# Cross attention in two stages: inputs sent a second time already turned, rows in pieces of 128/128/64, and the hidden rows halved out of their bank

## The chip, the cores and the metric

The kernel runs on one core of a Trainium2 chip. The metric is the device time of one execution in microseconds. The kernel before has a median of 288.2 us over three runs, from 284.4 to 289.52.

## The reference

For each of 16 sequences of 128 tokens, `x` is 128 x 320 and the context is 128 x 192, of which the last 4 tokens ("ca") are kept apart and the first 124 are the keys. There are 8 heads of 40 channels.

```python
query, keyt, valt = x @ Wq, enc @ Wk, enc @ Wv
hs      = mha(query, keyt, valt)                         # token attention, 124 keys
ca_q1   = einsum('btc,th->bch', ca, Wq_ca)[:, indices]   # 128 of 192 channels
ca_hs1  = mha(ca_q1, x, x)                               # channel attention
ca_hs2  = mha(ca_hs1 @ Wq, ca @ Wk_ca, ca @ Wv_ca)       # 4 keys
out     = (hs + ca_hs2) @ Wout + b_out + x
```

`mha` scales by 1/sqrt(40), takes the softmax over the keys and weighs the values. Inputs and output are fp32.

## The kernel before, in words

**Pairs.** The 16 sequences go through in 8 pairs. A prologue prepares the weights and the first pair. Then `pairs` runs one body for each pair: `first`, six times `mid` (a loop of two bodies, taken three times) and `last`. After them comes a short epilogue. The body of pair p holds four units (channel attention of its two sequences, `PV0` and `PV1`, then token attention, `PV2` and `PV3`). It also holds the front of pair p+1 (projections) and the end of pair p-1 (the output projection `out0`, `out1`). Every engine has its own instruction list, written by hand, and semaphores join them.

**Halves.** Most projections are made in the format fp32r, with each operand split in a high and a low half. `three` (L1035) multiplies high by high, high by low and low by high, so each group of rows costs three matmuls. `x` has 320 rows of channels in three chunks of 120 (L20 to L23, `KC`, `NC`), the last mostly padding: 9 matmuls for a product. The context has 192 rows in two chunks of 96: 6 matmuls.

**Turning.** `x`, the context and the hidden rows `hs` come with tokens on the partitions and are needed with channels there. TensorE turns them with an identity matrix (`turn`), ScalarE copies them from their bank (`front`, `turn_out`), and the halves are made behind that. GpSimd makes those of the next pair's context and `x` (`split_front`, L430 and the lines behind it, through `split_r`, L426 and L428). VectorE makes those of `hs` (`split_hidden`, L868 and the copy in front of it at L669).

**Two rings of banks.** `RING_A` and `RING_D` name the pieces that pass through two PSUM banks each, in order. A piece may be filled when the piece two places ahead of it in its ring has been drained (`fill_a`, `fill_d`). ScalarE drains ring A, VectorE drains ring D. Here `hsT0` and `hsT1` (turned hidden rows) are in ring A.

**The chain at the start of a pair.** Channel attention does not subtract its maxima from scores in place. VectorE takes the maxima of a unit (`maxima`, L772), splits them in three bf16 parts with four small instructions on eight columns (`split_max`, lines L669, L786, L669, L791), TensorE turns them (`turn_stack`), VectorE copies them in place (`place`, four copies at L669), and only then TensorE makes the scores again (`scores_turned`, L1206). For unit 1 this whole chain runs in the first 8 us of a pair. On TensorE `turn_stack(at, 1)` stands behind the first three matmuls of `out0` (in `add_hidden`).

**The rest.** `norm` (L817 to L830) divides by the softmax sums. `add_bias` on GpSimd adds `b_out` to `x` (L459), and `finish` (L880) adds that to the projection. `stack_ca` (L696 to L712) is a chain of nine VectorE instructions in the prologue that splits the ca channels; the turning of the first stack (`CA0`) waits for it. SyncE issues the loads and stores, ScalarE the load of `Wq`. Of the constants, `T` is 4, `HT` is 32, `KEYS` 124, `QW` 352.

Of the kernel before, what the change touches and what calls it, by code (L numbers as in the profile page):

```python
# [6 lines left out]
F32R = mybir.dt.float32r  # L26
# [16 lines left out]
CC = CAD // 2  # L43
HT = HEADS * T

# [9 lines left out]
MAX_COL = T * len(M_PART)  # L55

# [50 lines left out]


# [18 lines left out]
RING_A = Ring(["xT01", "xT2", "WcaT", "caQ", "caT", "WqT0", "WqT1", "QM", "WqT2", "MT", "ctxT",  # L127
               "k2T", "QT01", "G0", "V0", "G2", "V1", "XG"],
              of_a(0, 1), of_a(1, 1), of_a(1, 0), ["hsT0", "hsT1", "P3T"])
# [4 lines left out]
def attention(nc, x, ctx, Wq, Wk, Wv, Wq_ca, Wk_ca, Wv_ca, Wout, b_out, out):  # L134
    with ExitStack() as stack:
# [10 lines left out]
        wq = sb("wq", [KC, NC, QW])  # L146
        wk = sb("wk", [CC, 2, QW])
        wv = sb("wv", [CC, 2, HID])
        wk_ca = sb("wk_ca", [CC, 2, PAD])
        wv_ca = sb("wv_ca", [CC, 2, PAD])  # L150
        wout = sb("wout", [KC, NC, HID])
        wq_ca = sb("wq_ca", [T, PAD])

        wq_r = [sb(f"wq_r{i}", [KC, NC, QW], F32R) for i in range(2)]
        wk_r = [sb(f"wk_r{i}", [CC, 2, QW], F32R) for i in range(2)]
        wv_r = [sb(f"wv_r{i}", [CC, 2, HID], F32R) for i in range(2)]
        wout_r = [sb(f"wout_r{i}", [KC, NC, HID], F32R) for i in range(2)]
        bias = sb("bias", [128, HID])
# [3 lines left out]
        zeros = sb("zeros", [128, 2 * 2 * S])  # L162
        hmask = sb("hmask", [KC, NC, HEADS, T])

        ca_all = sb("ca_all", [B * T, CAD])
        ca_sel = sb("ca_sel", [B * T, S])
        caT = sb("caT", [CC, 2, B * T])
# [8 lines left out]
        wca_t = sb("wca_t", [KC, NC, T])  # L176
# [8 lines left out]
        x_sb = sb("x_sb", [S, 2, 2, PAD])  # L185
        ctx_sb = sb("ctx_sb", [S, 2, 2, CAD])
        xb = sb("xb", [S, 2, 2, HID])
        xT = sb("xT", [KC, NC, 2 * S])
# [115 lines left out]
        def _(sp):  # L304
# [33 lines left out]
            def body(at):  # L338
# [4 lines left out]
                if loads:  # L343
                    ahead = fixed(at.lin(2, 4))
                    x_used = fixed(RING_D.no(at, "PV1")[0] + 1)
# [1075 lines left out]
```

## Time and profile before

| what | us |
|---|---|
| median of three runs | 288.2 |
| the profiled execution | 289.45 |
| its span, first to last instruction | 287.7 |
| TensorE busy in it | 250.6 |
| VectorE busy in it | 227.9 |
| ScalarE busy in it | 115.2 |
| GpSimd busy in it | 89.9 |

All durations of single instructions come from that one execution. Its time is 1.75 us more than its span (what lies around the instructions) and 1.25 us more than the median. Times in a timeline count from the start of the span. Ends of TensorE matmuls are modelled, so the distance between two starts says more than a duration.

### The profile page before, as it was taken

How to read it: one execution, taken by the hardware profiler on the slowest of the kernel's cores; microseconds unless marked ns; L12 is line 12 of the kernel's file. 1: busy time of each engine (PE TensorE's matmuls, PEld its weight loads, DVE VectorE, ACT ScalarE, POOL GpSimd, SP SyncE). 2: the span in 40 equal slices, each digit the busy share in tenths (PEclk: the TensorE clock that was granted, in tenths of full speed). 3: DMA queues.
4: the chain of work that ended last, by engine and by line, in shares of the span. 5: the costliest groups of instructions: out<-in, count | busy, mean ns of one | idle time of the engine just before them, and what ended most of it. 6: DMA issues, size and time to landing. Idle time of an engine off the chain costs nothing.

```text
span 287.7 us, 6051 instructions
## 1 busy us (share of the span) xinstructions
PE 250.6 (87%) x1930; PEld 232.5 (81%) x1945; DVE 227.9 (79%) x565; ACT 115.2 (40%) x420; POOL 89.9 (31%) x156
## 2 busy tenths in 40 slices
PE   3418996999969999799979997999799979998985
PEld 2317985798958999699969996999799978997883
DVE  3996499677885797969897789787978797887684
ACT  4113551415325165335424542453363345253541
POOL 5791009120071403531362217220832064300000
PEclk9999998899997999999999999999999999999999
DMA  7900000022960300030003000300021001000101
GB/s 195 231 0 0 2 1 1 2 73 46 209 113 25 97 2 0 25 98 2 0 23 96 0 0 0 107 12 0 0 61 57 0 0 46 0 0 0 48 0 47
DMA packets 10741, 11.65 MB, mean 40 GB/s; under 512 B 930, under 2 KB 10726, under 8 KB 10726
## 3 DMA queue, kind: packets, MB, share of 16 engines
q1 hardware_dynamic: 10367, 11.05, 14.4%
q10 hardware_dynamic: 359, 0.41, 0.5%
q8 instruction: 8, 0.13, 0.2%
q14 instruction: 7, 0.06, 0.1%
HBM read 6.21 MB, written 2.62 MB: 31 GB/s over the span
## 4 chain that ended last, share of the span: by engine, by line
PE 65%; DVE 22%; issue 9%; DMA 2%; ACT 1%; DVEq 1%; SPq 0%
PE bank_a L1038 14%; PE bank_d L1038 9%; PE bank_d L1246 9%; PE scores L1218 9%; PE bank_d L1243 5%; PE turned L1033 5%; DVE ca_less L669 3%; PE bank_a L1147 3%; DVE neg_max L772 3%; PE bank_d L1099 2%; DVE ca_stack L669 2%; DVE hsT_r L669 2%; PE turned L1206 2%; PE bank_a L1033 2%; PE scores L1190 2%
## 5 line engine op out<-in xcount | busy, mean ns | idle before, releaser
L596 ACT ACTIVATE probs<-scores,neg_max 128x124 f32<-128x124 f32 x128 | 44.5, 377 | 14.0 <-DVE neg_max L772 14.0
L772 DVE TENSOR_REDUCE neg_max<-scores 128x4 f32<-128x512 f32 (+1 forms) x64 | 41.4, 675 | 3.8 <-PE scores L1218 1.7
L426 POOL TENSOR_TENSOR ctxT_r<-ctxT,zeros 96x512 fp32r<-96x512 f32 x7 | 8.9, 1267 | 87.1 <-ACT ctxT L504 87.1
L1038 PE MATMUL bank_a<-xT_r,wq_r 120*120 120x256 f32 (+1 forms) x216 | 32.2, 304 | 3.9 <-DVE wq_r L906 3.9
L1038 PEld LDWEIGHTS bank_a<-xT_r,wq_r 120*120 120x120 f32 (+1 forms) x216 | 28.9, 196 | 4.4 <-DVE wq_r L906 4.2
L1246 PE MATMUL bank_d<-v_sb,probsT 124*128 124x40 f32 x256 | 30.7, 278 | 0.1
L1246 PEld LDWEIGHTS bank_d<-v_sb,probsT 124*128 124x128 f32 x256 | 30.4, 192 | 0.3 <-issue 0.3
L1243 PEld LDWEIGHTS bank_d<-xg,probsT 128*128 128x128 f32 x256 | 30.2, 192 | 0.3 <-issue 0.2
L585 ACT ACTIVATE probsT<-turned 128x512 f32<-128x512 f32 x32 | 17.3, 594 | 32.3 <-remote 28.9
L1243 PE MATMUL bank_d<-xg,probsT 128*128 128x33 f32 x256 | 30.0, 272 | 0.0
L596 ACT ACTIVATION_READ_ACCUMULATOR probs<-scores,neg_max 128x1 f32 x128 | 28.3, 221 | 0.0
L1038 PE MATMUL bank_d<-wout_r,hsT_r 120*128 120x320 f32 x144 | 25.9, 318 | 0.2 <-DVE hsT_r L868 0.2
L1218 PE MATMUL scores<-k_blocks,qT 120*128 120x372 f32 (+2 forms) x96 | 24.4, 392 | 0.0
L752 DVE TENSOR_SCALAR k_blocks<-bank_d,hmask 120x248 f32<-120x248 f32 x48 | 19.1, 467 | 6.5 <-PE bank_d L1038 6.3
L1038 PEld LDWEIGHTS bank_d<-wout_r,hsT_r 120*128 120x128 f32 x144 | 21.7, 189 | 0.9 <-DVE hsT_r L868 0.6
L669 DVE COPY probsT<-turned 124x512 f32<-124x512 f32 x32 | 20.5, 683 | 1.7 <-PE turned L1033 1.7
L459 POOL TENSOR_TENSOR xb<-x_sb,bias 128x320 f32<-128x320 f32 x16 | 13.7, 875 | 25.0 <-DVE out_sb L880 25.0
L1218 PEld LDWEIGHTS scores<-k_blocks,qT 120*128 120x128 f32 x96 | 16.3, 204 | 6.1 <-issue 1.6
L1038 PE MATMUL bank_d<-ctxT_r,wk_r 96*120 96x248 f32 (+1 forms) x144 | 20.4, 288 | 0.6 <-DVE g_blocks L942 0.3
L1038 PEld LDWEIGHTS bank_d<-ctxT_r,wk_r 96*120 96x120 f32 (+1 forms) x144 | 18.3, 185 | 1.0 <-DVE g_blocks L942 0.6
L669 DVE COPY ca_less<-scores 32x128 bf16<-32x128 bf16 x64 | 14.0, 219 | 5.8 <-PE scores L1033 5.2
L1033 PE MATMUL turned<-ident,probs 128*124 128x128 f32 x128 | 17.1, 275 | 0.7 <-ACT probs L596 0.7
(151 smaller groups left out, 477.9 us busy)
## 6 DMA issues: line engine op xcount, KB each, us to landing
x_sb<-in_x SPq DMA_DIRECT2D x8, 320.0 KB, 3.1
vw_stack<-vw_part SPq DMA_DIRECT2D x16, 160.0 KB, 3.7
out<-out_sb SPq DMA_DIRECT2D x16, 160.0 KB, 1.8
ctx_sb<-in_ctx SPq DMA_DIRECT2D x8, 192.0 KB, 3.1
wq<-in_L_xattn_Wq ACTq DMA_DIRECT2D x1, 300.0 KB, 3.9
wout<-in_L_xattn_Wout SPq DMA_DIRECT2D x1, 300.0 KB, 7.5
wk<-in_L_xattn_Wk SPq DMA_DIRECT2D x1, 240.0 KB, 5.3
wv<-in_L_xattn_Wv SPq DMA_DIRECT2D x1, 240.0 KB, 5.7
```

Source lines behind the costliest of these rows:

```text
L426: gp.tensor_tensor(parts[0], src, zeros[0:rows, 0:n], ALU.add).then_inc(done, 1)
L459: gp.tensor_tensor(xb[:, par, b, :], x_sb[:, par, b, 0:HID], bias[:, :], ALU.add).then_inc(xb_made, 1)
L585: nc.scalar.activation(probsT[:, 4 * half:4 * half + 4, :], turned[half].rearrange("k (h q) -> k h q", h=4), ACT.Exp) \
L596: last = nc.scalar.activation(probs[:, h, 0:keys], scores[half][:, k * keys:(k + 1) * keys], ACT.Exp, bias=neg_max[:, h:h + 1], accum_out= ...
L669: return v.tensor_copy(dst, src)
L752: ins = v.tensor_scalar(k_blocks[:, c, j], src[0:KC, c * 2 * KEYS:(c + 1) * 2 * KEYS] .rearrange("p (b k) -> p b k", b=2), hmask[:, 0, j, ...
L772: v.tensor_reduce(neg_max[:, 4 * half:4 * half + 4], scores[half][:, 0:4 * keys].rearrange("q (h k) -> q h k", h=4), AX.X, ALU.max, negate ...
L1033: return nc.tensor.transpose(dst, src, (ident if eye is None else eye)[0:rows, 0:rows])
L1038: ins = mm(dst, stationary(a), moving(b), start=first and i == 0, stop=last and i == 2)
L1218: last = mm(scores[half][:, col:col + width], qT[0:rows, at.par, c, tok], keys[:, j:j + heads, b, :], start=True, stop=True)
L1243: last = mm(dst[:, h * (HT + 1):(h + 1) * (HT + 1)], probsT[:, h, :], xg[:, b, h, :], start=True, stop=True)
L1246: last = mm(dst[:, h * D:(h + 1) * D], probsT[0:keys, h, :], v_sb[0:keys, at.par, b, h * D:(h + 1) * D], start=True, stop=True)
```

## The change

- **Sent turned.** The host sends `x` three times (as it is, turned in chunks of 128, turned in chunks of 120) and the context once, turned. `Wq` turned, the ca columns, the picked ca channels and the masks come ready made as well. The turning of `x`, the context, `Wq` and ca on TensorE and the ScalarE copies behind it are gone, and with them 18 entries of ring A in the prologue become 9 and 12 in a middle body become 7.
- **128/128/64.** 320 rows now make two chunks of 128 and one of 64. The host writes those 64 rows twice, in the upper and in the lower half of the third chunk. The weight's third chunk holds its high half above and its low half below, so one pass makes two products: `X_PASSES` has 8 matmuls in the place of 9, `C_PASSES` 5 in the place of 6.
- **hs.** Columns 256 to 319 of `hs` are written a second time (384 columns in all) by GpSimd, one instruction for each sequence behind `norm(2)` and `norm(3)`. The turned rows go through ring D. ScalarE copies the high half from the bank, and VectorE makes the low half from the same bank. VectorE's copy of the high half is gone.
- **Bias.** `b_out` is a row of `wout_heads` that meets a row of ones in `v2_blocks`. GpSimd's `add_bias` is gone, and `finish` adds `x` itself.
- **Weights.** ScalarE makes the high halves of `wk`, `wv` and `wout`, GpSimd the low ones.

```diff
@@ rings
+X_PASSES = [(0, 0, 0), (3, 0, 0), (0, 1, 0), (1, 0, 1), (4, 0, 1), (1, 1, 1), (2, 0, 2), (2, 1, 2)]
+C_PASSES = [(0, 0, 0), (2, 0, 0), (0, 1, 0), (1, 0, 1), (1, 1, 1)]
...
 def of_a(end, front):
-    return (end * ["P3T"] + front * ["ctxT"] + end * ["hsT0", "hsT1"]
-            + front * ["xT01", "xT2", "QM", "MT", "XG", "QT01", "V0", "V1"])
+    return end * ["P3T"] + front * ["QM", "MT", "XG", "QT01", "V0", "V1"]
 def of_d(late, end, front):
-    return (["PV0"] + late * LATE_D[0] + end * ["out0"]
+    return (end * ["hsT0", "hsT1"] + ["PV0"] + late * LATE_D[0] + end * ["out0"]
@@ sync: first loads
+            load_xT(0)
+            sp.dma_start(caQ[:, :], ca_picked).then_inc(loaded_ca, 16)
+            load_ctx(0)
+            sp.dma_start(caT[:], ca_cols).then_inc(loaded_caT, 16)
+            sp.dma_start(wk[:, :, 0:HID], Wk).then_inc(loaded_wk, 16)
+            sp.dma_start(wv[:], Wv).then_inc(loaded_wv, 16)
+            load_xh(0)
+            for w2, w2_sb in ((Wk_ca, wk_ca), (Wv_ca, wv_ca)):
+                sp.dma_start(w2_sb[:], w2).then_inc(loaded_wca, 16)
...
@@ sync: in a body
+                    for b in range(2):
+                        sp.wait_ge(d_drained, out_made[b])
+                        store(b, before[b])
+                    if more:
+                        load_x(row, 1 - at.par)
+                if more and ahead:
+                    sp.wait_ge(x_split, split)
+                    load_xT(pair)
+                    sp.wait_ge(ctx_split, split)
+                    load_ctx(pair)
+                    sp.wait_ge(a_filled, xg_made)
+                    load_xh(pair)
@@ gpsimd
             def split_front(at):
-                pool.wait_ge(a_drained, RING_A.no(at, "ctxT")[0] + 1)
+                pool.wait_ge(a_filled, RING_A.ago(at, "V1") + 1)
+                pool.wait_ge(loaded_ctx, at.lin(16, 32))
                 split_r(ctxT[:].rearrange("p c n -> p (c n)"),
                         [t[:].rearrange("p c n -> p (c n)") for t in ctxT_r], at.lin(2, 2), ctx_split)
-                for i, (piece, c) in enumerate((("xT01", slice(0, 2)), ("xT2", slice(2, 3)))):
-                    pool.wait_ge(a_drained, RING_A.no(at, piece)[0] + 1)
...
+                pool.wait_ge(loaded_xT, at.lin(16, 32))
+                split_r(xT[:].rearrange("p c n -> p (c n)"),
+                        [t[:].rearrange("p c n -> p (c n)") for t in xT_r], at.lin(2, 2), x_split)
...
+            def body(at):
+                if at.kind != "last":
+                    split_front(at)
+                    stack_m(at)
                 for b in range(2):
+                    pool.wait_ge(d_drained, RING_D.no(at, f"PV{2 + b}")[0] + 1)
+                    gp.tensor_tensor(hs[:, b, HID:], hs[:, b, HID - 64:HID], zeros[:, 0:64], ALU.add) \
+                        .then_inc(hs_twice, 1)
@@ scalar
+            def high_hidden(at, b):
+                n, bank = RING_D.no(at, f"hsT{b}")
+                act.wait_ge(d_filled, n + 1)
+                copy(hsT_r[0][:, b], bank_d[bank][:, 0:XC * S].rearrange("p (c n) -> p c n", c=XC)) \
+                    .then_inc(hs_high, 1)
@@ vector
-            def split_hidden(at, b):
-                base = 4 * (PAIRS - 1) if at == "epilogue" else at.lin(4, -4)
-                dve.wait_ge(a_drained, RING_A.no(at, f"hsT{b}")[0] + 1)
-                copy(hsT_r[0][:, b], hsT[:, b]).then_inc(hs_split, 1)
-                dve.wait_ge(hs_split, base + (2 * b + 1))
-                v.tensor_tensor(hsT_r[1][:, b], hsT[:, b], hsT_r[0][:, b], ALU.subtract) \
-                    .then_inc(hs_split, 1)
+            def low_hidden(at, b):
+                src = piece(at, f"hsT{b}")[:, 0:XC * S].rearrange("p (c n) -> p c n", c=XC)
+                dve.wait_ge(hs_high, at.lin(2, b - 1))
+                v.tensor_tensor(hsT_r[1][:, b], src, hsT_r[0][:, b], ALU.subtract) \
+                    .then_inc(d_drained, 1)
...
                 maxima(unit(at, 1), S)
                 if not first:
-                    split_hidden(at, 0)
+                    low_hidden(at, 0)
                 split_max(at, 1)
+                if not first:
+                    low_hidden(at, 1)
                 if more:
                     norm(at, 0)
...
-                    split_hidden(at, 1)
@@ tensor
             def add_hidden(at, b, dst, first, last):
...
+                    got_d(at, f"hsT{b}")
+                pe.wait_ge(w_parts, 6)
+                for i, (w, half, c) in enumerate(X_PASSES):
+                    ins = mm(dst[:, 0:HID], hsT_r[half][:, b, c, :], wout_r[:, w, :],
+                             start=first and i == 0, stop=last and i == len(X_PASSES) - 1)
+                    if b == 0 and i == 2 and at != "epilogue":
+                        turn_stack(at, 1)
...
                 if not first:
                     turn_probs3(at)
-                if more and not first:
-                    front(at, "ctxT")
                 scores_turned(at, 0)
                 channel_scores(unit(at, 1), at, 1)
...
-                    turn_hidden(at, "hsT0", 2, prev)
-                    turn_hidden(at, "hsT1", 3, prev)
+                    turn_hidden(at, 0)
+                    turn_hidden(at, 1)
```

VectorE at the start of a middle body, from the maxima of unit 1 on (`ISA` and `REGISTER_ALU` rows only work out semaphore values). Before:

```order
L772 TENSOR_REDUCE neg_max<-scores 128x4 [waits scored]
L865 ISA
L669 CAST hsT_r<-hsT 120x384 [waits a_drained]
L867 REGISTER_ALU
L868 TENSOR_TENSOR hsT_r<-hsT,hsT_r 120x384 [waits hs_split]
L783 ISA
L669 ISA [waits maxed]
L669 COPY ca_stack<-neg_max 128x2x4
```

And after the change, from the same place:

```order
L755 TENSOR_REDUCE neg_max<-scores 128x4 [waits scored]
L647 ISA
L848 ISA [waits d_filled]
L849 TENSOR_TENSOR hsT_r<-bank_d,hsT_r 128x384 [waits hs_high]
L766 ISA
L643 ISA [waits maxed]
L643 COPY ca_stack<-neg_max 128x2x4
```

In front of `split_max` the pair of `hsT_r` instructions that read SBUF alone has become one that reads the bank.

VectorE behind the last instruction of `split_max` in the same body. Before:

```order
L791 TENSOR_TENSOR ca_stack<-max_rest,ca_stack 128x2x4
L673 ISA
L817 RECIPROCAL recip<-bank_d 128x8 [waits d_filled]
L819 TENSOR_TENSOR by_head<-bank_d,recip 128x256 [waits inverted]
L823 TENSOR_REDUCE scores<-by_head 128x32 [waits d_drained]
L796 REGISTER_ALU
L669 COPY ca_less<-scores 32x128 [waits stack_turned]
```

And after the change:

```order
L774 TENSOR_TENSOR ca_stack<-max_rest,ca_stack 128x2x4
L647 REGISTER_ALU
L848 REGISTER_ALU [waits d_filled]
L849 TENSOR_TENSOR hsT_r<-bank_d,hsT_r 128x384 [waits hs_high]
L647 REGISTER_ALU
L800 RECIPROCAL recip<-bank_d 128x8 [waits d_filled]
L802 TENSOR_TENSOR by_head<-bank_d,recip 128x256 [waits inverted]
L806 TENSOR_REDUCE scores<-by_head 128x32 [waits d_drained]
L779 REGISTER_ALU
L643 COPY ca_less<-scores 32x128 [waits stack_turned]
```

The halving of `hsT1` has moved from behind `finish(0)` to a place between `split_max` and `norm(0)`, ahead of `place`. Since `hsT1` is two places ahead of `out0` in ring D, TensorE may fill `out0` only behind it.

GpSimd from the start of a middle body. Before, with each step waiting for a drained piece of ring A:

```order
L426 TENSOR_TENSOR ctxT_r<-ctxT,zeros 96x512 [waits a_drained]
L427 ISA
L428 TENSOR_TENSOR ctxT_r<-ctxT,ctxT_r 96x512 [waits ctx_split]
L436 REGISTER_ALU
L426 TENSOR_TENSOR xT_r<-xT,zeros 120x512 [waits a_drained]
```

And after the change, from the last instruction of the body ahead (in the unrolled place between the two bodies of the loop):

```order
L489 TENSOR_TENSOR hs<-hs,zeros 128x64 [waits d_drained]
L445 REGISTER_ALU
L446 REGISTER_ALU [waits a_filled]
L439 TENSOR_TENSOR ctxT_r<-ctxT,zeros 128x512 [waits loaded_ctx]
L440 REGISTER_ALU
L441 TENSOR_TENSOR ctxT_r<-ctxT,ctxT_r 128x512 [waits ctx_split]
L439 TENSOR_TENSOR xT_r<-xT,zeros 128x768 [waits loaded_xT]
L441 TENSOR_TENSOR xT_r<-xT,xT_r 128x768 [waits x_split]
```

The last `hs` instruction waits for `norm(3)` of the body ahead. Behind it nothing of the new body's TensorE or ScalarE work is waited for any more, and the six instructions of before on 512, 512 and 256 columns have become four on 512 and 768.

## Rows read from the trace of the kernel before

**Rows 1.** The page, part 2: GB/s moved, in 40 slices of 7.2 us.

```profile
GB/s 195 231 0 0 2 1 1 2 73 46 209 113 25 97 2 0 25 98 2 0 23 96 0 0 0 107 12 0 0 61 57 0 0 46 0 0 0 48 0 47
```

**Rows 2.** Stretches: length, busy PE, PEld, DVE, ACT, POOL, granted clock, DMA share, GB/s.

```profile
78.20:86.20 8.00, 5.40 (x47) 4.94 (x47) 6.83 (x15) 2.93 (x7) 6.01 (x6) 1.00 0.73 125
86.20:89.60 3.40, 3.16 (x12) 2.63 (x12) 2.43 (x7) 1.08 (x2) 0.47 (x1) 0.50 0.16 53
119.30:149.20 29.90, 28.19 (x230) 26.52 (x231) 24.82 (x65) 12.97 (x50) 10.43 (x18) 1.00 0.09 30
```

**Rows 3.** Timeline, middle pair: start us, us, instruction, idle ahead and its releaser.

```profile
88.20 0.63 PE L1206 MATMUL turned<-ca_less,m_rows 128*128 128x512 bf16 x1 [0.24 <-issue]
...
140.82 0.38 PE L1206 MATMUL turned<-ca_less,m_rows 128*128 128x512 bf16 x1
140.88 0.49 DVE L830 TENSOR_TENSOR hs<-bank_d,recip 128x320 f32<-128x320 f32 x1
...
141.46 1.29 DVE L772 TENSOR_REDUCE neg_max<-scores 128x4 f32<-128x512 f32 x2
...
142.78 1.45 POOL L428 TENSOR_TENSOR ctxT_r<-ctxT,ctxT_r 96x512 fp32r<-96x512 f32 x1
143.13 1.51 DVE L868 TENSOR_TENSOR hsT_r<-hsT,hsT_r 120x384 fp32r<-120x384 f32 x1
...
145.19 1.26 POOL L426 TENSOR_TENSOR xT_r<-xT,zeros 120x512 fp32r<-120x512 f32 x1 [0.97 <-ACT xT L504]
145.42 1.08 DVE L791 TENSOR_TENSOR ca_stack<-max_rest,ca_stack 128x8 f32 x1
...
146.65 0.23 PE L1033 MATMUL scores<-ident,ca_stack 128*128 128x128 bf16 x1 [1.24 <-DVE ca_stack L791]
...
148.83 0.38 PE L1206 MATMUL turned<-ca_less,m_rows 128*128 128x512 bf16 x1 [0.34 <-DVE ca_less L669]
```

**Rows 4.** Timeline of the first pair, GpSimd and VectorE, 43 to 47 us.

```profile
43.03 1.27 POOL L426 TENSOR_TENSOR ctxT_r<-ctxT,zeros 96x512 fp32r<-96x512 f32 x1 [20.29 <-ACT ctxT L504]
43.23 1.10 DVE L669 CAST ca_stack<-neg_max 128x8 bf16<-128x8 f32 x1
...
44.37 0.17 DVE L786 TENSOR_TENSOR max_rest<-neg_max,ca_stack 128x8 f32<-128x8 f32 x1
...
44.58 2.36 DVE L669 CAST ca_stack<-max_rest 128x8 bf16<-128x8 f32 x1
...
45.64 1.26 POOL L426 TENSOR_TENSOR xT_r<-xT,zeros 120x512 fp32r<-120x512 f32 x1
46.98 0.19 DVE L791 TENSOR_TENSOR ca_stack<-max_rest,ca_stack 128x8 bf16<-128x8 f32 x1
```

**Rows 5.** The chain in order of time, 150 to 170 us: start, us, what.

```profile
151.05 1.32 PE bank_d L1038 x9
...
160.64 2.17 PE bank_a L1038 x18
...
166.17 1.81 PE bank_a L1038 x12
```

**Rows 6.** Groups of instructions by shape: busy us, mean ns of one.

```profile
L880 DVE TENSOR_TENSOR out_sb<-bank_d,xb 128x320 f32<-128x320 f32 x16 | 7.8, 491 | 4.8 <-PE bank_d L1038 4.6
...
L426 POOL TENSOR_TENSOR xT_r<-xT,zeros 120x256 fp32r<-120x256 f32 x7 | 5.1, 732 | 0.0
...
L415 POOL TENSOR_TENSOR m_parts<-m,zeros 128x64 bf16<-128x64 f32 x7 | 2.2, 318 | 32.2 <-ACT m L504 32.2
```

**Rows 7.** Timeline of the prologue, the chain of `stack_ca`.

```profile
12.88 2.26 PE L1038 MATMUL bank_a<-xT_r,wq_r 120*112 120x256 f32 x9 [3.85 <-DVE wq_r L906]
...
16.06 2.80 DVE L712 COPY ca_stack<-ca_parts 128x256 bf16<-128x256 bf16 x2
...
21.12 1.83 DVE L712 COPY ca_stack<-ca_parts 128x256 bf16<-128x256 bf16 x3
...
23.01 1.03 PE L1033 MATMUL bank_d<-ident,ca_stack 128*128 128x128 bf16 x8 [7.27 <-DVE ca_stack L712]
```

More of the change, by code:

```diff
@@ L338, in body @@
             def body(at):
-                loads = at.kind != "last" and not (at.a == 0 and at.b + 2 >= PAIRS)
-                if at.kind != "first":
+                more, ahead = at.kind != "last", at.a != 0 or at.b + 2 < PAIRS
+                first = at.kind == "first"
+                if not first:
                     before = [fixed(at.lin(2, b - 2)) for b in range(2)]
                     out_made = [fixed(RING_D.no(at, f"out{b}")[0] + 1) for b in range(2)]
-                if loads:
-                    ahead = fixed(at.lin(2, 4))
-                    x_used = fixed(RING_D.no(at, "PV1")[0] + 1)
-                if at.kind != "first":
+                    if more:
+                        row = fixed(at.lin(2, 2))
+                if more and ahead:
+                    pair = fixed(at.lin(1, 2))
+                    split = fixed(at.lin(2, 4))
+                    xg_made = fixed(RING_A.no(at, "XG")[0] + 1)
+                if not first:
                     for b in range(2):
@@ L599, in exps @@
                     last.then_inc(exped, 1)
-            for name in ("WcaT", "caQ", "caT", "WqT0", "WqT1"):
-                setup(name)
             front("prologue", "QM")
-            setup("WqT2")
+            act.wait_ge(loaded_wv, 16)
+            high_weight(wv, wv_r, CP - 1)
             front("prologue", "MT")
-            src = piece("prologue", "ctxT")[0:CC, :].rearrange("p (c n) -> p c n", c=2)
-            copy(ctxT_r[0][:], src).then_inc(ctx_split, 1)
-            copy(ctxT[:], src).then_inc(a_drained, 1)
             setup("k2T")
@@ L658, in _ @@
             pairs(act, body)
-            turn_out("epilogue", "hsT0", hsT[:, 0])
-            turn_out("epilogue", "hsT1", hsT[:, 1])
+            for b in range(2):
+                act.wait_ge(last_turned, b + 1)
+                copy(hsT_r[0][:, b], scores[b][:, 0:XC * S].rearrange("p (c n) -> p c n", c=XC)) \
+                    .then_inc(hs_high, 1)
             copy_probs3("epilogue")
@@ L1033, in turn, with passes @@
                 return nc.tensor.transpose(dst, src, (ident if eye is None else eye)[0:rows, 0:rows])
-            def three(dst, stationary, moving, first=True, last=True):
-                for i, (a, b) in enumerate(((0, 0), (0, 1), (1, 0))):
-                    ins = mm(dst, stationary(a), moving(b), start=first and i == 0,
-                             stop=last and i == 2)
+            def passes(dst, steps, stationary, moving, first=True, last=True):
+                for i, (w, half, c) in enumerate(steps):
+                    ins = mm(dst, stationary(w, half, c), moving(w, half, c),
+                             start=first and i == 0, stop=last and i == len(steps) - 1)
                 return ins
@@ L1115, in front @@
                 par = 0 if at == "prologue" else 1 - at.par
-                seen = 16 if at == "prologue" else at.next().half(16, 16)
                 split = (lambda per: per) if at == "prologue" else (lambda per: at.lin(per, 2 * per))
@@ L1307, in _ @@
             front("prologue", "MT")
-            front("prologue", "ctxT")
             setup("k2T")
             front("prologue", "QT01")
+            pe.wait_ge(made, 6)
             front("prologue", "MsT")
@@ L1392, in _ @@
             add_hidden("epilogue", 0, dst, True, False)
-            turn_hidden("epilogue", "hsT1", 3, RING_D.no("epilogue", "out0")[0] - 1)
+            turn_last(1)
             turn_probs3("epilogue")
```

532 lines of the change are left out of this document (240 added, 292 removed).

## The prediction

> **What bounds the kernel now.** I read the table of slices first [rows 1]: loads run at 195 and 231 GB/s in the first two slices and hardly later, so they can bound the prologue alone. The stretches come next [rows 2]. A middle pair (119.3 to 149.2) has TensorE busy 28.2 of 29.9 us. So work taken from TensorE counts, except where another engine ends a wait, and that is in a pair's first 8 us, where a chain stands. The timeline of one such pair [rows 3] shows it: `scores_turned(0)` starts at 140.82, `norm(3)` ends at 141.37, the maxima of unit 1 at 142.75, `split_max` at 146.50, TensorE turns at 146.65 after 1.24 us idle, and `scores_turned(1)` starts at 148.83. That is 8.0 us from one to the other, and VectorE sets it. The remaining 21.9 us up to the next `scores_turned(0)` (29.9 less 8.0) belong to TensorE.
>
> In that chain an instruction on eight columns, the last of `split_max`, takes 1.08 us at 145.42, and the subtraction at 143.13 takes 1.51. Both end just behind a GpSimd instruction (145.19 + 1.26 = 146.45; 142.78 + 1.45 = 144.23, and then 0.4 of its own). The first pair shows the pattern whole [rows 4]. The first step waits at 43.23 for GpSimd's instruction (43.03 + 1.27), the second passes in 0.17 as GpSimd starts its next, the third waits 2.36 us through two GpSimd instructions that stand back to back (the second starts at 45.64), and the fourth takes 0.19. So VectorE instructions with SBUF on both sides wait for GpSimd, and where GpSimd does not wait for its own result between two instructions VectorE does not get in. `split_max` took 3.9 us there (43.23 to 47.17), against 0.85 for four undisturbed steps of 0.17 to 0.19 with their gaps.
>
> The Trainium skill, SBUF — State Buffer, section "SBUF: two separate sides", gives this a rule: the port pair that VectorE and GpSimd share is an exclusive lock, held for the whole instruction, against VectorE instructions with two SBUF inputs or in a two-port mode; the loser blocks. The trace agrees for the subtractions, and for the eight-column copy of 2.36 us as well. By that page one would count the new halving, which reads its bank, as free of the lock.
>
> **The change, part by part.** Prices are from the profiled execution, 289.45 us.
>
> 1. *TensorE in the long part of a middle pair.* `out1` has one matmul less (1.32/9 = 0.15 us), the projections of `x` three less (2.17/18 = 0.12 each, 0.36), the late key projection two less (0.12 each, 0.24), the values two less (1.81/12 = 0.15, 0.30) [rows 5]. That is 1.05 us. The values stand behind the last maxima of the pair, where VectorE is nearly level with TensorE, so I count half of them: **0.9 us a pair**, bounds 0.75 and 1.05. Six pairs: -5.4. The turning of `ctxT` and `x` lay in the first 8 us, where TensorE idles anyway: nothing beyond the idle.
>
> 2. *The start of a middle pair.* Count t from `scores_turned(0)`. What goes on VectorE is the copy of the high half and the blocked subtraction, 143.13 + 1.51 - 142.75 = 1.9 us behind the maxima [rows 3]. In its place `low_hidden(0)` reads 384 columns out of the bank: 0.49 for 320 [rows 6] makes 0.56. So `split_max` could start at t = 1.93 + 0.56 = 2.5 in the place of 3.7. But GpSimd no longer waits for ScalarE's copies. It does the doubled columns behind `norm(3)` (t = 0.55, start 0.65, 0.32 us by the 64-column row in [rows 6]), then the context's high half (1.27), from t = 2.35 its low half (to 3.65), then at once `x`'s high half on 768 columns and its low half. 256 columns cost 0.73 and 512 cost 1.26 [rows 3, 6], so 768 cost 1.79: to 5.4, and 5.5 to 7.3. By the pattern of [rows 4], the first step of `split_max`, ready at 2.5, meets the low half of the context and waits through `x`'s high half to 5.4; the second passes; the third waits to 7.3; the fourth ends at 7.5. Then `low_hidden(1)`, 0.56, moved here from behind `finish(0)`. From the end of `split_max` to `scores_turned(1)` it took 148.83 - 146.50 = 2.3 us. Sum: 7.5 + 0.56 + 2.3 = **10.4 in the place of 8.0, +2.4 us**. TensorE's side agrees: `out0` waits for `hsT1` at 8.1, then needs 0.23 for the first product and 3 x 0.15 before `turn_stack`, about 8.9; that is the moment at which VectorE is through `norm(0)` and wants to place. The wait holds on TensorE the rest of `out0`, `KT2` and both scores behind it, and ScalarE's exponentials wait for these. Bounds: -1.8 if nothing is blocked (2.5 + 0.85 + 0.56 + 2.3 = 6.2) and +3.2 if it also pays half of the 1.7 us below. Five pairs have a start of 8.0; the first middle pair already took 10.0 (78.2 to 88.20, [rows 2, 3]), so it loses 0.4. Together +12.4.
>
> 3. *Prologue.* `CA0` starts at 23.01, released by `stack_ca`, which itself starts behind the splits of `Wq` at 12.8 (the wait that ends at 12.88) and takes 10.1 us, because GpSimd splits weights beside it: two copies 2.80, but three later ones 1.83, 0.6 each [rows 7]. Undisturbed it is some 3.5 us (five at 0.6, four short). Now nothing is turned first, `Wq`'s extra columns go through in the same splits, and GpSimd has only low halves. VectorE waits for about 1.3 MB of loads (turned `x`, `Wq`, the context and the masks, by their shapes), which at the mean of 213 GB/s of the first two slices [rows 1] take 6.1 us, so they are in at about 7; its four splits take 3.8, so `stack_ca` starts at 10.8; with 1.7 us of blocking it ends at 16: 7 us earlier. The turning of the context and six matmuls in the first projections save another 1.5. **-8.5**, bounds -3.5 (the blocking stays as it was) and -11.
>
> 4. *First pair.* The `xT` turns go, but ScalarE's new copy of `wout` stands ahead of the exponentials of unit 0, and GpSimd starts its splits behind the low halves of `wout`, about 4 us into the pair, where `KT2` waits for them. I take 0.9 of the tail as in 1 and 0.8 of the 3.9 us in `split_max`: **-1.7**, bounds -3.5 and +0.5.
>
> 5. *Last pair and epilogue.* No splits beside it. `low_hidden` twice (1.12) and 0.67 on TensorE now precede `turn_stack` where a copy and a subtraction (0.36 + 0.56) did: +0.9. The last `hsT` loses VectorE's copy, -0.3; the doubled columns lie beside `out0`. **+0.6**, bounds 0 and +1.5.
>
> Bias and `add_bias`: 0. GpSimd idles there now; `finish` costs what it did. More loads: 0 in the pairs, where the DMA share is 0.09 [rows 2]; in the prologue they are in 3.
>
> Sum: -5.4 + 12.4 - 8.5 - 1.7 + 0.6 = **-2.6 us**, 286.85 in the place of 289.45. The median of before is 288.2, so the same ratio (0.991) gives **285.6 us**.
>
> **Rivals.**
>
> *The first step meets the other GpSimd instruction.* Ready at 2.5 against a boundary at 2.35 is near. If GpSimd is 0.2 later, the step waits for the context's high half alone, the second passes, the third waits for both behind it to 5.4 + 0.2, and the start takes 5.7 + 0.56 + 2.3 = 8.5: 1.9 less in five pairs. Time 276.2. If this holds in every second pair only (one of the two bodies follows the loop's branch), about 281.
>
> *No blocking at all*, -1.8 in place of +2.4 for five pairs and 2 less for the first: -25.6, time 262.7. For it speaks that the halves of `hs` now come from the bank; against it 1.08 us for eight columns in the steady pair [rows 3].
>
> *The clock drops in each pair: slower.* In 78.2 to 86.2 TensorE was busy 5.4 of 8 us, and behind that the granted clock was 0.50 for 3.4 us (1.2 GHz in the place of 2.4) [rows 2]. `PV0` may now start only behind `low_hidden(0)`, at 2.6, and I put its 16 products at 1.8 us. So TensorE would be idle from t = 4.4 to 8.2 in one piece. Its work up to `scores_turned(1)` is 8.0 less the idle of 1.24 and 0.34, less ten turns at some 0.11: 5.3 of 10.4. If that costs the clock each time, the price is at most half of 3.4, 1.7 us, for five pairs: +8.5 us, time 294.1, 2% above; it decides from a fall of the clock in at least four of the five pairs. For it: more idle than in the stretch that lost the clock. Against it: part of the slow matmuls would run while VectorE places. At 1.3 us each it is 292.1. The Trainium skill, TensorE: Matmul & The Clock Gate, section "HAM oscillation — how this bites in real kernels", warns of idle gaps on TensorE that recur; the trace shows one such gap with its price.
>
> *The prologue isn't shorter.* With -3.5 in the place of -8.5, time 290.6.
>
> **Chances.** Blocked starts as summed, 0.36; the nearer boundary in all or half of the pairs, 0.27; no blocking, 0.09; clock drops, 0.21; prologue, 0.07. A difference of 2% is about what a measurement of this kernel can tell from no change: 282.4 and 294.0. Faster by over that: 0.09, most of the 0.27 (0.22), and 0.09 of the first case with a prologue at its bound, 0.40. Slower: 0.17 of the clock case and 0.02, 0.19. Within: 0.41. Range 269 to 295: it holds all but the case without blocking and the tail of the clock case. The likeliest alone, by its bounds, is 281 to 290.
>
> **What would show it.** In a middle pair of the profile after: distance between the two `scores_turned` near 10.4 (8.5 and 6.2 by the rivals); two of the four steps of `split_max` above 1.5 us; an idle of TensorE ahead of `out0` of over 3 us; pairs of 31.4 us; four GpSimd splits without a gap behind `norm(3)`; `CA0` near 16. The forecast is wrong if the steps of `split_max` stay at 0.2 us, or if `CA0` is still behind 20.

## The result and the profile after

The changed kernel takes **301.94 us** (median of 10 runs, 301.0 to 304.27), and the kernel before took 290.21 us on the same chip (10 runs, 284.4 to 293.68). The ratio is 1.053, with a 95% interval of 1.0455 to 1.0604: about 5% slower. It is higher than 301.94/290.21 = 1.040 because it compares only the fast runs of both kernels, those near the fastest of their own, and all the ratios below are made so. The forecast was 285.6 us, and 301.94 lies outside its range of 269 to 295.

The page of the kernel after: span, busy time, the granted clock in 40 slices of 7.6 us, and two groups of instructions.

```profile
span 302.1 us, 5632 instructions
...
PE 246.9 (82%) x1762; PEld 224.6 (74%) x1770; DVE 223.8 (74%) x547; ACT 105.2 (35%) x392; POOL 71.1 (24%) x128
...
PEclk9999959999599977999599977999599877997999
...
L1177 PE MATMUL bank_d<-xg,probsT 128*128 128x33 f32 x256 | 30.7, 275 | 7.4 <-DVE hsT_r L849 6.1
...
L1215 PE MATMUL bank_d<-vw_stack,probs3T 128*128 (+1 forms) x16 | 8.2, 521 | 22.7 <-DVE hsT_r L849 22.2
```

The clock line dips at equal distances, once a pair. The last group is `out0`'s first product: TensorE stood idle ahead of it for 22.7 us, of which 22.2 waited for a low half of the hidden states. I cut both traces at `scores_turned(0)` of each pair:

| us | before | after | difference | forecast |
|---|---|---|---|---|
| up to the first pair | 40.9 | 32.9 | -8.0 | -8.5 |
| first pair | 37.3 | 36.8 | -0.5 | -1.7 |
| first middle pair | 32.6 | 33.8 | +1.2 | -0.5 |
| each of five middle pairs | 30.0 | 34.1 | +4.1 | +1.5 |
| last pair and end | 27.0 | 28.2 | +1.2 | +0.6 |

With unrounded cuts the six middle pairs are 21.7 us longer, where +7.0 was forecast. The traces differ by +14.4 us where -2.6 was forecast, and 14.7 of these 17.0 us lie in the middle pairs.

The timeline of a middle pair after, VectorE, GpSimd and TensorE (start us, us, instruction, idle ahead and its releaser); it answers to [rows 3].

```profile
137.57 0.38 PE L1140 MATMUL turned<-ca_less,m_rows 128*128 128x512 bf16 x1 [0.42 <-DVE ca_less L643]
...
138.71 1.26 POOL L439 TENSOR_TENSOR ctxT_r<-ctxT,zeros 128x512 fp32r<-128x512 f32 x1 [0.19 <-issue]
...
139.42 0.55 DVE L849 TENSOR_TENSOR hsT_r<-bank_d,hsT_r 128x384 fp32r<-128x384 f32 x1
139.88 0.17 DVE L643 CAST ca_stack<-neg_max 128x8 f32 x1
140.05 1.27 POOL L441 TENSOR_TENSOR ctxT_r<-ctxT,ctxT_r 128x512 fp32r<-128x512 f32 x1
140.09 1.25 DVE L769 TENSOR_TENSOR max_rest<-neg_max,ca_stack 128x8 f32<-128x8 f32 x1
...
140.12 1.97 PE L1177 MATMUL bank_d<-xg,probsT 128*128 128x33 f32 x16 [1.01 <-DVE hsT_r L849]
141.28 1.80 POOL L439 TENSOR_TENSOR xT_r<-xT,zeros 128x768 fp32r<-128x768 f32 x1
141.49 1.62 DVE L643 CAST ca_stack<-max_rest 128x8 f32 x1
143.15 1.80 POOL L441 TENSOR_TENSOR xT_r<-xT,xT_r 128x768 fp32r<-128x768 f32 x1
143.26 1.75 DVE L774 TENSOR_TENSOR ca_stack<-max_rest,ca_stack 128x8 f32 x1
144.91 0.54 DVE L849 TENSOR_TENSOR hsT_r<-bank_d,hsT_r 128x384 fp32r<-128x384 f32 x1
...
145.79 0.63 PE L1215 MATMUL bank_d<-vw_stack,probs3T 128*128 x1 [3.70 <-DVE hsT_r L849]
...
149.63 1.08 PE L1140 MATMUL turned<-ca_less,m_rows 128*128 128x512 bf16 x2
```

Four GpSimd instructions stand one behind the other from 138.71 to 144.95, and three of the four steps of `split_max` end within 0.1 us of the end of one. Counted from `scores_turned(0)`, the last step ends at t = 7.44 (7.5 was forecast), TensorE's idle piece is 142.09 to 145.79, t = 4.5 to 8.2, as the rival of the clock had it. But `scores_turned(1)` comes at t = 12.1 and not at 10.4. The same pair in stretches shows why (columns as in [rows 2]):

```profile
137.57:143.90 6.33, 3.51 (x31) 2.97 (x30) 5.85 (x8) 1.87 (x5) 5.36 (x5) 1.00 0.00 0
143.90:150.70 6.80, 4.91 (x18) 4.24 (x19) 4.90 (x12) 0.38 (x1) 1.06 (x1) 0.50 0.01 5
150.70:171.70 21.00, 20.20 (x165) 19.11 (x165) 15.86 (x45) 9.51 (x43) 2.47 (x10) 1.00 0.25 78
```

TensorE was busy 3.51 of the first 6.33 us, and behind that the granted clock is 0.50, the level of 1.2 GHz, for 6.8 us. The trace has such a piece of 6.8 us in each middle pair, at 75.6, 109.8, 143.9, 178.0, 212.2 and 246.3, and one more of 3.4 us at 239.5; before, one of 3.4 us stood in all of them together, at 86.2 [rows 2]. Only one execution of the kernel before was traced, with a mean granted clock of 0.988; in those run beside the experiments it was 0.957 to 0.994, so some of them lost more of it, and no trace shows where.

The prologue answers to [rows 7]:

```profile
8.10 0.26 DVE L658 TENSOR_TENSOR wq<-wca_t,masks 128x96 f32<-128x96 f32 x1 [5.49 <-DMA wca_t<-in_Wq_ca]
...
12.20 1.14 DVE L692 COPY ca_stack<-ca_parts 128x256 bf16<-128x256 bf16 x2
...
13.59 1.22 DVE L692 COPY ca_stack<-ca_parts 128x256 bf16<-128x256 bf16 x3
...
14.87 1.03 PE L999 MATMUL bank_d<-ident,ca_stack 128*128 128x128 bf16 x8 [1.13 <-DVE ca_stack L692]
```

The last load is in at 8.10 (I had put 7), but nothing is held, and `CA0` starts at 14.87 (16 forecast, 23.01 before).

### The profile page after: what moved, and what is told of

It reads as the page before. It is cut to its first block, busy times and chain, and to the rows that moved or that the text cites. A ratio compares the mean times of both kernels' runs of the same rounds, so it can differ in the third digit from the quotient of the medians.

```text
span 302.1 us, 5632 instructions
## 1 busy us (share of the span) xinstructions
PE 246.9 (82%) x1762; PEld 224.6 (74%) x1770; DVE 223.8 (74%) x547; ACT 105.2 (35%) x392; POOL 71.1 (24%) x128
## 4 chain that ended last, share of the span: by engine, by line
PE 70%; DVE 18%; issue 5%; DMA 2%; POOL 2%; ACT 1%; DVEq 1%; ACTq 0%; POOLq 0%
PE bank_a L1004 12%; PE scores L1152 10%; PE bank_d L1180 8%; PE bank_d L1226 8%; PE bank_d L1004 6%; PE bank_d L1177 5%; DVE ca_stack L643 5%; PE turned L999 4%; PE bank_a L1084 3%; DVE max_rest L769 3%; PE turned L1140 3%; PE scores L1124 2%; PE bank_d L1048 2%; DVE ca_less L643 2%; DMA wca_t<-in_Wq_ca 2%
## 5 line engine op out<-in xcount | busy, mean ns | idle before, releaser
L577 ACT ACTIVATE probs<-scores,neg_max 128x124 f32<-128x124 f32 x128 | 44.6, 375 | 10.7 <-DVE neg_max L755 10.7
L1004 PE MATMUL bank_a<-xT_r,wq_r 128*120 128x256 f32 (+1 forms) x192 | 29.1, 305 | 11.7 <-DVE xT_r L670 11.7
L1177 PE MATMUL bank_d<-xg,probsT 128*128 128x33 f32 x256 | 30.7, 275 | 7.4 <-DVE hsT_r L849 6.1
L1004 PEld LDWEIGHTS bank_a<-xT_r,wq_r 128*120 128x120 f32 (+1 forms) x192 | 25.8, 196 | 11.9 <-issue 11.7
L1180 PEld LDWEIGHTS bank_d<-v_sb,probsT 124*128 124x128 f32 x256 | 30.7, 192 | 0.0
L1226 PE MATMUL bank_d<-wout_r,hsT_r 128*128 128x320 f32 x128 | 29.0, 377 | 0.0
L489 POOL TENSOR_TENSOR hs<-hs,zeros 128x64 f32<-128x64 f32 x16 | 5.1, 320 | 92.3 <-DVE hs L813 92.3
L1215 PE MATMUL bank_d<-vw_stack,probs3T 128*128 (+1 forms) x16 | 8.2, 521 | 22.7 <-DVE hsT_r L849 22.2
L428 POOL TENSOR_TENSOR m_parts<-m,zeros 128x64 bf16<-128x64 f32 x7 | 2.3, 325 | 100.5 <-ACT m L498 100.5
L1226 PEld LDWEIGHTS bank_d<-wout_r,hsT_r 128*128 128x128 f32 x128 | 25.6, 243 | 0.1
L735 DVE TENSOR_SCALAR k_blocks<-bank_d,masks 120x248 f32<-120x248 f32 x48 | 19.1, 467 | 4.8 <-PE bank_d L1004 4.7
L1004 PE MATMUL bank_d<-ctxT_r,wk_r 128*120 128x248 f32 (+1 forms) x120 | 20.6, 322 | 2.0 <-POOL ctxT_r L441 1.6
L1215 PEld LDWEIGHTS bank_d<-vw_stack,probs3T 128*128 128x128 f32 x16 | 3.5, 225 | 23.7 <-issue 22.8
```

The costliest lines, as they stand in the source:

```text
L577: last = nc.scalar.activation(probs[:, h, 0:keys], scores[half][:, k * keys:(k + 1) * keys], ACT.Exp, bias=neg_max[:, h:h + 1], accum_out= ...
L735: ins = v.tensor_scalar(k_blocks[:, c, j], src[0:KC, c * 2 * KEYS:(c + 1) * 2 * KEYS] .rearrange("p (b k) -> p b k", b=2), hmask[:, 0, j, ...
L1004: ins = mm(dst, stationary(w, half, c), moving(w, half, c), start=first and i == 0, stop=last and i == len(steps) - 1)
L1177: last = mm(dst[:, h * (HT + 1):(h + 1) * (HT + 1)], probsT[:, h, :], xg[:, b, h, :], start=True, stop=True)
L1180: last = mm(dst[:, h * D:(h + 1) * D], probsT[0:keys, h, :], v_sb[0:keys, at.par, b, h * D:(h + 1) * D], start=True, stop=True)
L1215: return mm(dst[:, 0:HID], probs3T[:, b, :], vw_stack[:, bass.ds(seq, 1), :].rearrange("p g n -> p (g n)"), **group)
```

## The experiments

Three batches of four kernels; the kernels of a batch share a chip and the runs of the kernel before, whose median was 293.23, 290.89 and 290.95 us. The theory: the held steps of `split_max` and the clock that falls behind them are the whole loss. The rivals: the new order of VectorE's rows is the loss; GpSimd's work costs the same wherever it stands; the clock is a mere side effect.

In what follows, the start of a pair is the time from `scores_turned(0)` to `scores_turned(1)`, the tail is the rest of the pair, and t counts from `scores_turned(0)`. A step is one of the four small instructions of `split_max`, 0.17 to 0.20 us long when nothing is beside it; a held step is one that takes longer. "Half clock" is a granted clock of 0.50.

**1. Fill TensorE's idle time**, steps left held.

```diff
+                if not first:
+                    for i in range(28):
+                        turn(turned[i % 2][:, 0:S], ident[:, :], S)
```

> The changed kernel with 28 turnings of the identity behind PV0 in every middle and the last pair, into a bank that nobody reads then. They fill TensorE's idle of 3.7 us (28 x 0.11 = 3.1 us) and change nothing else. Theory (idle of TensorE costs its clock, on top of the blocked steps): the clock stays at 1.0 through the pairs, the start of a pair falls from 12.1-12.3 to 10.4, a pair from 34.1 to about 32, the time from 302 to about 290. Rival (the loss is all in the blocked steps and the order of the pieces, and the clock only falls where nothing waits for TensorE): pairs stay at 34.1, time 300 to 303.

295.24 us, ratio 1.0156 (0.9985 to 1.0326), above the expected 290. The middle pairs fell to 31.7 to 32.5 us, but the last rose to 35.9, since the filler stood there too and half clock lay beside it for 10.2 us.

**2. GpSimd waits** for the pair's eight steps of `split_max`, those of unit 1 last, before it halves `x`. (The texts on record for runs 6 and 10 say sixteen; the semaphore counts eight for each pair.)

```diff
                 pool.wait_ge(loaded_xT, at.lin(16, 32))
+                pool.wait_ge(max_split, at.lin(8, 8))
```

> The changed kernel, but GpSimd waits for split_max of unit 1 before it halves x (the context is halved where it was). Theory (GpSimd's instructions block the steps of split_max, and that makes the idle that costs the clock): no step over 1.3 us, split_max ends at about t=4.2 in place of 7.4, scores_turned(1) at 7.0, no fall of the clock, pairs 28.5 to 29, time about 270. Rival (moving the halves of hs into ring D is the cause, blocked or not): start 10 or more, time over 290. Rival (x is now halved too late for its projection): start 7, but an idle ahead of QM, time 275 to 285.

280.88 us, ratio 0.9698 (0.9585 to 0.9811). One step is still held, 1.25 us. Behind the first middle pair (33.0 us, with 6.8 us at half clock) starts took 7.7 to 9.2 us. There half clock came for 3.4 us in three of the five pairs, which took 30.3 us where it did and 28.7 to 28.8 where not.

**3. Leave out the halving.** GpSimd halves eight columns of the context and of `x` in each pair but the first; the rest of their two halves is left out.

```diff
-                split_r(xT[:].rearrange("p c n -> p (c n)"),
-                        [t[:].rearrange("p c n -> p (c n)") for t in xT_r], at.lin(2, 2), x_split)
+                split_r(xT[:].rearrange("p c n -> p (c n)")[:, 0:8],
+                        [t[:].rearrange("p c n -> p (c n)")[:, 0:8] for t in xT_r], at.lin(2, 2), x_split)
...
```

> Leaves out part of the computation: GpSimd halves only 8 columns of the context and of x for every pair behind the first, with the same semaphores. Theory: the steps of split_max take 0.2 us each, start of a pair 6.2, pairs 27.5, time about 264; this is the price of all blocking with all that follows from it. Rival (ring D is the cause): start 10 or more, time over 290.

271.87 us, ratio 0.9376 (0.9271 to 0.9482). In the middle pairs behind the first all steps take 0.17 to 0.20 us, the starts 7.0 us and the pairs 28.0 to 28.1, but for one with 7.8 and 29.3.

**4. The order of VectorE's rows alone.**

```diff
                 if not first:
                     low_hidden(at, 0)
+                    low_hidden(at, 1)
                 split_max(at, 1)
-                if not first:
-                    low_hidden(at, 1)
```

> The changed kernel with low_hidden(1) ahead of split_max(1). The blocked steps stay. Theory: split_max ends near t=7.9, turn_stack follows at once instead of at 9.4, scores_turned(1) near 10; TensorE's idle is split by the first part of out0, so the clock may fall for 3.4 in place of 6.8 us; pairs 32 to 33, time 288 to 297. Rival (the order of the two is indifferent because split_max sets the chain): pairs stay at 34, time 300 to 303.

295.63 us, ratio 1.0198 (1.0095 to 1.03). `out0` no longer waits for the held steps, behind the first middle pair starts are 10.5 to 10.7 us and pairs 31.9 to 33.2, but the steps stay held (1.01, 1.72, 1.75 us) and each middle pair keeps its 6.8 us at half clock. Of the 6 us between a pair of the changed kernel (34.1) and one without halving (28.1) the order carries 1 to 2, and only because it stands behind held steps (11 and 12 below).

**5. The changed kernel again**, beside the next three.

> The changed kernel as it is, beside three variants of it on the same chip, so that these can be compared with it and not with the kernel before alone. Both theories expect about 1.05 of the kernel before, middle pairs of 34.1 us with starts of 12.2 us, and 6.8 us at half clock in each pair.

302.56 us, ratio 1.0425 (1.0325 to 1.0524). As in the first trace, 6.8 us at half clock lie in each middle pair; behind the first (33.7 us) the pairs take 34.0 us in the mean and the starts 12.3 to 12.5.

**6. Edits 2 and 4 together.**

> GpSimd waits for a pair's first sixteen maxima steps before it halves x, and both hidden-state low halves come ahead of the second strip's maxima. Each edit alone gave 0.970 and 1.020 of the kernel before. If the length of the first run of idle time on TensorE decides whether the clock falls, the order helps here where it did not alone: at most one step of the maxima is held (1.25 us), the start is 7 to 8 us, fewer pairs lose clock than with the GpSimd wait alone, and the time is 272 to 279 us. If the two edits do not meet, the order costs its own 2% and the time is about 286 us.

276.1 us, ratio 0.9548 (0.9451 to 0.9644). Behind the first middle pair (33.1) the pairs take 28.0 to 28.1 us, one 29.3. One wait and one moved line turn 1.04 into 0.955.

**7. The halves made at the end of the pair before**, all of the computation done.

```diff
+                    if ahead_of(at):
...
+                        if b == 0:
+                            pool.wait_ge(max_split, at.lin(8, 12))
+                        pool.wait_ge(done, at.lin(2, 5))
+                        gp.tensor_tensor(low[:].rearrange("p c n -> p (c n)"),
...
+                if ahead_of(at):
+                    act.wait_ge(loaded_ctx, at.lin(16, 48))
+                    copy(ctxT_r[0][:], ctxT[:]).then_inc(ctx_split, 1)
```

> The halves of the next context and x are made at the end of the pair before: the high halves by ScalarE after its last copies, the low ones by GpSimd between its doublings of the hidden states, where VectorE is at the last probabilities. All of the computation is done. If the held maxima steps and the clock that falls behind them are the whole loss, no eight-column step takes over 0.25 us in the starts of the middle pairs from the second on, starts are 6.7 to 7.5 us, half clock comes in few pairs, these take 28 to 29 us, and the time is 265 to 272 us, near the 271.9 us of the run that left the halving out. If the GpSimd work costs VectorE the same wherever it stands, it is the products and copies at the end of a pair that are held, by about 1.5 us for each low half, pairs stay at 31 us, and the time is about 281 us.

275.2 us, ratio 0.9511 (0.9417 to 0.9604), above the expected time but with the expected pairs: 28.0 to 28.1, one of 29.5. The first pair took 36.6 us where it took 34.3 without the halving (run 3). Its own halves still stand in its start, where TensorE waits 1.24 us for the context's low half, and half clock lay there for 6.8 us where it was 3.4; I had counted neither. GpSimd's work beside the last products cost VectorE little. The timeline of its start:

```profile
130.23 1.81 POOL L511 TENSOR_TENSOR xT_r<-xT,xT_r 128x768 fp32r<-128x768 f32 x1
130.52 0.88 ACT L522 ACTIVATE hsT_r<-bank_d 128x384 fp32r<-128x384 f32 x2
131.17 0.55 DVE L878 TENSOR_TENSOR hsT_r<-bank_d,hsT_r 128x384 fp32r<-128x384 f32 x1
131.64 0.44 DVE L672 CAST ca_stack<-neg_max 128x8 f32 x1
```

The subtraction that reads a bank takes its 0.55 us beside the running GpSimd instruction; the eight-column copy from SBUF to SBUF waits for its end at 132.04.

**8. The filler in the middle pairs alone**, 32 turnings.

> 32 identity turnings, whose result is thrown away, on TensorE behind PV0 in the middle pairs only; the last pair has none. The maxima steps stay held as in the changed kernel. If the clock is what the held steps cost beyond their own length, the middle pairs take 31.9 us (34.1 less 2.2), the last 28.2 us again (35.8 with the filler in it), and the time is about 288 us, 0.99 of the kernel before. If filling TensorE's idle time is worth nothing, the time is that of the changed kernel, about 302 us, or more by the 32 turnings.

291.59 us (10 runs), ratio 1.0175 (1.0122 to 1.0229), against 302.56 us for the changed kernel on that chip. The last pair is back at 27.5. Here is one middle pair and its TensorE timeline:

```profile
131.80:163.50 31.70, 29.91 (x244) 27.76 (x245) 26.41 (x63) 11.96 (x47) 8.92 (x15) 1.00 0.17 53
```

```profile
134.59 1.97 PE L1177 MATMUL bank_d<-xg,probsT 128*128 128x33 f32 x16 [1.00 <-DVE hsT_r L849]
136.39 3.69 PE L999 MATMUL turned<-ident 128*128 128x128 f32 x32
140.29 0.41 PE L1215 MATMUL bank_d<-vw_stack,probs3T 128*128 x1 [0.21 <-issue]
```

With TensorE kept at useless work, the clock stays at 1.00 through the pair, the steps are held as before (1.25, 1.64, 1.76 us), `scores_turned(1)` comes at t = 10.6 and the pair takes 31.7 us: the forecast's 10.4 and 31.5, once its condition, the full clock, holds. In every second pair the clock still fell for 3.4 us, and these took 32.8 to 32.9; with it in three of six pairs 288 us was not reached.

**9. GpSimd's instructions cut into four**, nothing else moved.

```diff
-                gp.tensor_tensor(parts[0], src, zeros[0:rows, 0:n], ALU.add).then_inc(done, 1)
+                q = n // 4
+                for i in range(4):
+                    ins = gp.tensor_tensor(parts[0][:, q * i:q * i + q], src[:, q * i:q * i + q],
+                                           zeros[0:rows, 0:q], ALU.add)
+                ins.then_inc(done, 1)
...
```

> The changed kernel with each of GpSimd's four long instructions (1.27 us on 512 columns, 1.80 us on 768) cut into four of a quarter of the columns, 0.3 to 0.5 us each. If a small VectorE instruction is held for the rest of the one GpSimd instruction that runs, the three held steps take at most 0.5 us each instead of 1.25, 1.62 and 1.75 us, the start falls to about 9 us, and the time is 275 to 285 us. If it is held for as long as GpSimd has instructions of the kind one behind the other, the steps take as long as before or longer (one of 4 us or more), and the time stays at 300 us or above.

277.47 us, ratio 0.9448 (0.934 to 0.9556). VectorE and GpSimd in the start of a middle pair:

```profile
132.74 0.46 POOL L441 TENSOR_TENSOR ctxT_r<-ctxT,zeros 128x128 fp32r<-128x128 f32 x1
132.89 0.34 DVE L776 TENSOR_TENSOR max_rest<-neg_max,ca_stack 128x8 f32<-128x8 f32 x1
...
133.28 1.70 POOL L446 TENSOR_TENSOR ctxT_r<-ctxT,ctxT_r 128x128 fp32r<-128x128 f32 x4
133.37 0.40 DVE L650 CAST ca_stack<-max_rest 128x8 f32 x1
133.91 0.28 DVE L781 TENSOR_TENSOR ca_stack<-max_rest,ca_stack 128x8 f32 x1
```

Pieces of 0.46 us stand as close as before, yet VectorE gets in between two of them. Here the wait is for the one instruction that runs, not for a row of them. One step in all the traces was held through two GpSimd instructions, the 2.36 us of [rows 4] in the kernel before; no run explains it. GpSimd pays for it: 1.70 us for 512 columns, against 1.27 in one piece. Behind the first middle pair the clock still falls in four of five pairs, in one of them twice; they took 28.9 to 30.7 us, and the one without a fall 28.1.

**10. The kernel before with the wait of 2.**

```diff
+                pool.wait_ge(max_split, at.lin(8, 8))
                 for i, (piece, c) in enumerate((("xT01", slice(0, 2)), ("xT2", slice(2, 3)))):
```

> The kernel before with GpSimd waiting for the pair's first sixteen maxima steps ahead of the halves of x, as in the variants of the changed kernel. It gives the change its fair counterpart: both without a held step of the maxima. There one step of 1.08 us is held per pair and the clock never falls in the middle pairs, so the wait should be worth 0.9 us in each of six pairs: about 285 us, 0.98 of the kernel before. The changed kernel without held steps took 0.955, which would leave the change itself 2 to 3% faster. If instead the wait makes the halves of x late for the queries, the pairs stay at 30 us and the time is 290 us.

282.4 us, ratio 0.9642 (0.9546 to 0.9738), more than I expected. The pairs fell from 30.0 to 29.0 as expected, the first pair from 37.3 to 34.7 as well, which I had not counted.

**11 and 12. GpSimd waits ahead of the context's halves already**, without and with edit 4.

```diff
                 pool.wait_ge(loaded_ctx, at.lin(16, 32))
+                pool.wait_ge(max_split, at.lin(8, 8))
```

> The changed kernel with GpSimd waiting for the pair's maxima steps ahead of the context's halves already, and nothing else moved. No step is held (0.17 to 0.20 us each), so by the theory of the held step the start is 7.0 us, as with both edits, the clock falls in few pairs, and the time is 271 to 277 us. If the halves of the context come too late for the keys (they would end at about 7 us of a pair, and the keys' product comes at about 8 us), TensorE stands 1 us there and pairs take 29 us: 282 us.

> The same wait ahead of the context's halves, and both low halves of the hidden states ahead of the second strip's maxima. If the order of VectorE's rows matters only as long as a step is held, this is equal to the run with the wait alone within 1%, 271 to 277 us. If the order helps by itself, as the 276.1 against 280.9 us of the two earlier runs may say, it is 2% below that.

275.37 us, ratio 0.9452 (0.9384 to 0.952), and 276.41 us, ratio 0.9489 (0.943 to 0.9549). Their intervals overlap: without a held step no gain from the order can be seen. Behind the first middle pair (33.3) one added line gives the changed kernel pairs of 28.1 to 28.2 us, one 29.3; with edit 4 too they took 28.6, two 29.3. TensorE waits only 0.34 us for the context's low half. Runs 6, 7, 9, 11 and 12 can't be told apart by their intervals. The best of them are versions faster than both kernels, by 5% than the one before and by 9% than the changed one (276.1 and 275.2 against 302.56 on one chip).

## Why the prediction was wrong

**What held.** The tail of a middle pair: 21.95 us in the kernel before with its wait (29.05 less 7.1) and 21.1 in runs 6 to 8 (28.1 less 7.0, 31.7 less 10.6), so -0.85 where the forecast had -0.9. The length of the held start: the end of `split_max` (7.44 against 7.5), the idle piece of TensorE, and the +2.4 as it shows at full clock in run 8 (10.6 against 10.4). The prologue, -8.0 for -8.5.

**Right in length, not in its steps.** By my reading of [rows 4] VectorE doesn't get in between two GpSimd instructions that stand back to back, so one step was to wait from 2.5 to 5.4 through two of them, and another to 7.3. The trace has three held steps instead, of 1.25, 1.62 and 1.75 us, each let go at the end of the next GpSimd instruction. The end came out because both ways the chain ends with `x`'s low half, the last of the four. Run 9 shows the difference: by my reading four pieces back to back in the place of one would have let nothing in, and they took the time from 302 to 277 us, a ratio of 0.9448.

**The step that failed** is "the clock drops in each pair", set aside as a rival with a chance of 0.21 and "at most half of 3.4, 1.7 us" a pair. It came in every middle pair, and the piece at half clock was 6.8 us and not 3.4. I took the single piece before [rows 2] as the size of any such piece, though it was the answer to one stretch (5.40 of 8.00 us busy), and I gave its return less than an even chance although I had worked out more idle (5.3 busy of 10.4).

Idle ahead of the fall doesn't explain the length. These stretches lie ahead of a fall and directly behind it (columns as in [rows 2]), first in run 10, then in the first pair of the changed kernel, then behind the fall of the pair shown above:

```profile
77.65:83.98 6.33, 3.51 (x30) 3.17 (x29) 4.22 (x11) 1.47 (x4) 4.21 (x5) 1.00 0.70 118
83.99:87.40 3.41, 3.16 (x14) 2.94 (x14) 2.59 (x9) 0.39 (x1) 1.15 (x2) 0.51 0.11 37
...
31.75:38.08 6.33, 5.00 (x48) 4.67 (x48) 6.12 (x15) 2.46 (x4) 3.44 (x3) 1.00 0.21 58
38.09:41.50 3.41, 1.84 (x10) 1.28 (x8) 3.28 (x9) 0.00 (x0) 3.33 (x3) 0.50 0.00 0
...
143.90:147.31 3.41, 1.52 (x6) 1.32 (x7) 2.69 (x5) 0.00 (x0) 1.06 (x1) 0.50 0.00 0
```

Run 10 was busy 3.51 of 6.33 us ahead of its fall, like the pair shown above, and had 3.4 us at half clock; the first pair was busy 5.00 and had 6.8. Behind the fall it is the other way: run 10 and [rows 2] were busy 3.16 us of the first 3.4, the two that had 6.8 only 1.84 and 1.52. In the pair shown TensorE's idle piece, which I had forecast to t = 8.2, goes on for 1.9 us behind the fall at t = 6.3. No run was made to test whether that is the reason.

The price of the fall: 34.0 us a pair with it (run 5) and 31.7 without (run 8), 2.4 us in five pairs, and 1.8 in the first middle pair (33.7 and 31.9). That is 13.6 of the missing 14.7 us. By medians, run 8 is 11.0 us below run 5, with three pieces of 3.4 us left.

**Smaller misses.** The first pair gained 0.5 for 1.7. It, too, holds 6.8 us at half clock (from 38.1) where 3.4 stood before; that this is the whole difference was not tried alone. The last pair cost 1.2 for 0.6; 3.4 us of half clock, from 273.6, lie at its start, and before there was none there. I see this in the traces only.

**What the change is worth.** The held steps cost 31.7 less 28.1, 3.6 us a pair, and the clock 2.4 more. With neither, the change stands against the kernel before with its own wait, runs 11 and 10 on one chip: 275.37 against 282.4 us, a ratio of about 0.975. Its parts work; the gain was lost because GpSimd, freed of its waits for ScalarE, ran its four long instructions into the one short chain that TensorE waits for.

**Open:** which pair loses the clock for 3.4 us when little is idle (every second one in run 8, one behind the first in runs 6, 7 and 11, two in run 12), how long a piece of half clock lasts, and the 6.8 us in each of the first two pairs of runs 2, 4 to 7, 9, 11 and 12, where, once no step is held, the first middle pair waits 2.7 to 2.8 us for the copies of `vw_stack` (runs 6, 7 and 11). No run took that wait away.

## What to carry to other kernels

An engine that is freed of a wait starts earlier, and its first long instruction may fall onto the shortest, most urgent instructions of another; before counting it a gain, look what it will run beside, and let it wait for those (one semaphore wait took the ratio here from 1.0425 to 0.9452). Price an idle piece of TensorE twice: its own length, and the half clock behind it (3.4 or 6.8 us in these traces), and when the idle comes back in each iteration count that price in each. To find out which of the two it is, fill the idle with work that nobody needs.

## What the hardware showed that I had not expected

- Half clock lasted 6.8 us in every middle pair of the changed kernel, behind 3.51 busy of 6.33 us in the pair shown, and 3.4 us in run 10 behind the same 3.51 of 6.33. Other lengths were seen only at the end of a kernel (and 10.2 us in the last pair of run 1).
- VectorE's eight-column steps took up to 1.77 us beside long GpSimd instructions (1.25, 1.62 and 1.75 in the pair shown), 0.28 to 0.41 beside pieces of 0.46, and 0.17 to 0.20 alone: each waits for the end of the one that runs, but for the 2.36 us of [rows 4]. The copies are held like the subtractions (1.62 us), while the subtraction that reads its bank never was (0.54 to 0.56 us).
- The Trainium skill, SBUF — State Buffer, section "SBUF: two separate sides", has the lock held for one instruction, and by whichever starts first; the runs agree but for that one step of 2.36 us, and run 9 shows what follows from it: pieces back to back let the other engine in, which my reading of [rows 4] had denied.
